# Layer 1's attention: queries and keys stored transposed in DRAM and loaded as stacks of 96 rows, the diagonal cleared by a POOL select

## The chip, the cores and the metric

The kernel runs as one program on one core of one Trainium2 chip. The metric is device time in microseconds. Three runs of the kernel before took 3897.04, 3899.13 and 3908.89 us; the median is 3899.13 us. One more execution was profiled.

## The reference

Four transformer layers work on x (4 batches, 512 tokens, 512 features, float32). Each is an attention block and a feed-forward block, both behind a layer norm and both added to x. The change lies in layer 1's attention (the second of the four), which attends causally over a context with 16 heads of 32 features:

```
qp = q @ Wq.T                                 # q = layernorm(x), 512 -> 512
kv = latent_kv @ Wkv_expand.T                 # context 128 -> 1024
k, v = jnp.split(kv, 2, axis=-1)
scores = einsum('bhqd,bhkd->bhqk', qh, kh) / sqrt(32)
scores = where(tril, scores, finfo.min)
out = einsum('bhqk,bhkd->bhqd', softmax(scores), vh)
return out @ Wout.T
```

## The kernel before

The program is a row of stages, one after the other, each with its own list of work per engine, written out by hand; semaphores tie the lists together. A token tile is 128 tokens, TB = 4 tiles make a batch, S = 512. Every float32 product that must be exact is made of float32r parts: a value is kept as hi (rounded) and lo (the rest), and a product is hi x hi + hi x lo + lo x hi.

Layer 1's attention is three stages.

**Inputs** (`stage_norm` with `tokens`, `stage_project` "q1", `stage_keys_values`, joined in one room). The norm writes x normed, token by token, into `q_g`. Keys and values are made for all 16 token tiles (6 products of 128x512 each, L1893), evacuated by ACT and DVE into `k_g` and `v_g`, then the queries: POOL copies a tile, PE turns it (L1774), 12 products (L1784), DVE puts the result back in `q_g`. The context's hi and lo parts are stored to DRAM as `k_hi` and `k_lo` for the later layers (L1876).

**Attention** (`stage_attend`, here with 2 heads of 32). It runs over GROUPS = 32 groups, each one batch and two heads; a group's turn is a slot. A slot has 8 pairs n of a token tile and a head. POOL builds, for each head, a stack of columns (hi, lo, hi of q; hi, hi, lo of k; L988 to L1018), PE turns the stacks by matrix transposes (`turn_q`, `turn_k`, `turn_max`, all L1100), ACT and DVE move them out of PSUM. A score is then one product of depth 96 (L1132), to which a second product adds the causal mask on the diagonal tile (L1135); DVE takes the row maximum (L1325). The maxima, as hi and lo, are written into the query stack, which is turned a second time. The transposed score, now minus its maximum, is a product of depth 98 (L1146) with a mask product (L1149), ACT takes the exponential (L1296), and PE multiplies it by the values (L1163). In slot s PE interleaves the transposed scores of group s, the scores of group s + 2 and the stacks of group s + 3.

SP has one task in this stage, `clear_slots` (L2689, L2690): it writes zeros over two DRAM buffers that the next block scatters into (4 MB and 12 MB) and over one row of a third.

**Output** (`stage_project` "o1"): as for the queries, and adds to x.

Layers 2 and 3 use `stage_attend_shared` (4 heads of 16). Its slots do by DMA what layer 1 does on PE: SP loads a group's stacks from transposed tensors in DRAM (12 DMAs, L1491 and L1494), sends the maxima to DRAM (`tops`, L1499) and reads them back into the stack's last two rows (4 DMAs, L1510):

```
            def slot(s, place, j, ahead):
                if ahead >= 1:
                    send_max(place + 1, s + 1)
                if ahead >= 3:
                    if not is_first(s):
                        sp.wait_ge(scoredT, PAIRS * s)
                    load(place + 3, j)
                if ahead >= 1:
                    put_max(place + 1, s + 1)
```

Of the kernel before, what the change touches and what calls it, by code (L numbers as in the profile page):

```python
# [6 lines left out]
ALU = mybir.AluOpType  # L7
# [7 lines left out]
P = 128  # L15
# [213 lines left out]
def stage_norm(k, nm, xT=None, tokens=None, rows=None, joined=None, beside=None, before=None, bank=0):  # L229
# [9 lines left out]
    with stage_room(k, joined) as room:  # L239
# [40 lines left out]
        def _(dve):  # L280
# [34 lines left out]

            measure(0)
# [16 lines left out]
        def _(act):  # L333
# [32 lines left out]

            apply(0, 0)
# [12 lines left out]
        def _(pe):  # L380
            with pe.Fori(0, B) as b:
                for u in range(TB):
# [5 lines left out]
                    mm.then_inc(turned, 1)  # L388

# [508 lines left out]
def stage_attend(k, nm, q_g, k_g, v_g, groups, heads, hd, causal, factor, onto_x=False, beside=None, queries=None):  # L898

    H = heads
    SHARED_KV = H == 4
    W = P // 2 if SHARED_KV else P
    HPS = P // W
    NK = 2 // HPS
    VH = 1 if SHARED_KV else H
    USED = 3 * hd
    OW = P // H  # L920
    PAIRS = H * TB
    HALF = PAIRS // 2
    RING = 2 * H
    SLOTS = 4
    Q_OPS, K_OPS = 4, 6 if SHARED_KV else 3
    MASKED = -1e30


    if SHARED_KV:
        LAST, VALUES, MAX, RES, Q, K = 1, (5, 9, 13), (8, 11), 7, (3, 15), (12,)  # L930
    else:
        LAST, VALUES, MAX, RES, Q, K = 0, (2, 4, 6), (3, 4), 2, (1, 6), (5, 7)
    with stage_room(k) as room:
# [4 lines left out]

        arr = [sb(f"arr{r}", [P, TB, H, W], F32R) for r in range(SLOTS)]
        arr_k = sb("arr_k", [P, TB, 2, W], F32R)  # L940
        qT = [sb(f"qT{r}", [P, 2, S], F32R) for r in range(2)]
        qT_max = [sb(f"qT_max{r}", [P, 2, S], F32R) for r in range(2)]
        kT = [sb(f"kT{r}", [P, 2, S], F32R) for r in range(SLOTS)]
        vals = [sb(f"vals{r}", [P, TB, VH, OW]) for r in range(2)]
        probs = [sb(f"probs{n}", [P, S]) for n in range(RING)]
        resT = sb("resT", [P, S])
        maxima, inv = sb("maxima", [P, TB, H]), sb("inv", [P, TB, H])
        gap = sb("gap", [P, 8])
        result = sb("result", [P, TB, H * hd]) if onto_x else None
        if causal:  # L950
            ident16, mask, maskT = sb("ident16", [P, P], BF16), sb("mask", [P, P], BF16), sb("maskT", [P, P], BF16)
        score, scoreT, res, turn = room.banks[0:2], room.banks[2:4], room.banks[4], [room.tiles(n) for n in (5, 6)]
        (cleared, consts, keys_cleared, stacked_q, stacked_k, turned_q, turned_k0, turned_k1, turned_max, turned_res, moved_q, moved_ka, moved_kb, moved_max,
         res_moved, finished, scored, maxed, max_put, scoredT, exped, valued, vals_kept, inv_made, added) = k.sems(
            ctx, nm, "cleared consts keys_cleared stacked_q stacked_k turned_q turned_k0 turned_k1 turned_max turned_res moved_q moved_ka moved_kb moved_max "
            "res_moved finished scored maxed max_put scoredT exped valued vals_kept inv_made added")
        CONSTS = 6 if causal else 3

        def all_slots(engine, slot):


            slot(0, 0, SLOTS, None)
            rounds = (groups - 1 - SLOTS) // SLOTS
            with engine.Fori(0, rounds) as j:
                for r in range(SLOTS):
                    slot(SLOTS * j + r + 1, (r + 1) % SLOTS, SLOTS, j)
            for s in range(SLOTS * rounds + 1, groups):
                slot(s, s % SLOTS, groups - 1 - s, (s - 1) // SLOTS)
# [4 lines left out]
        def per_head(t, g):  # L973

            return t[:, bass.ds(g, 1), :, :].rearrange("p o t (h d) -> p (o t h) d", d=hd)
# [1926 lines left out]
```

## Time and profile before

| what | us |
|---|---|
| median of three runs | 3899.13 |
| the profiled execution, whole | 3866.58 |
| its span, first to last instruction | 3865.0 |
| inputs of layer 1's attention, 645.0 to 748.6 | 103.6 |
| attention until its first exponential, 748.6 to 779.3 | 30.7 |
| attention from there to its end, 779.3 to 1112.3 | 333.0 |
| output projection, 1112.3 to 1180 | 67.7 |

The profile is of one execution. Times in it count from the span's start. PE is TensorE, PEld its weight load, DVE VectorE, ACT ScalarE, POOL GpSimd, SP SyncE; a q behind a name is the engine's sequencer. PEclk is the granted TensorE clock as a share of 2.4 GHz. In rows, `out<-in` are tiles by the program's names, and a name in square brackets after a time is what ended the engine's idle time before the instruction. In a view of busy time by stretch a row has the stretch, its length, the busy time (and instructions) of PE, PEld, DVE, ACT and POOL, then PEclk, the busy share of the 16 DMA engines and GB/s moved. In a timeline it has the start, the length, the engine and the line.

### The profile page before, as it was taken

What the parts mean: (1) busy time and instruction counts of PE and PEld (TensorE: products, weight loads), DVE (VectorE), ACT (ScalarE), POOL (GpSimd) and SP (SyncE); (2) the same over time, 40 slices, a digit from 0 to 9 for tenths busy, and PEclk for the clock granted to TensorE, in tenths of its full rate; (3) what the DMA queues carried; (4) which work ended last, traced back from release to release, by engine and by line L of the source; (5) the groups of instructions that cost most, each with busy time, mean ns of one, the idle gap of its engine ahead of it and who ended that gap; (6) DMA issues with size and microseconds to landing.
All of it is one profiled execution on the core that took longest, in us unless ns stands there. A gap on an engine that the chain in (4) does not pass through costs nothing. (4 is left out here: it accounts for less than half of the span.)

```text
span 3865.0 us, 62264 instructions
## 1 busy us (share of the span) xinstructions
PE 3227.9 (84%) x16914; PEld 2254.7 (58%) x16918; DVE 2331.7 (60%) x3995; ACT 1878.8 (49%) x3267; POOL 608.3 (16%) x901
## 2 busy tenths in 40 slices
PE   4339996899985399956999789899899589979998
PEld 2127775666663288843333367788777333337886
DVE  6964445455535233347899545566556798965565
ACT  5643333255532155534777633466533477773343
POOL 2420000444420300021000130122111000010000
PEclk7669998999997599976999899999999699989999
DMA  4324444220001333334222252476644322212223
GB/s 145 137 99 137 138 138 130 104 82 0 0 12 54 111 109 103 109 114 153 53 52 53 80 184 93 154 245 238 209 137 128 119 53 52 57 31 80 95 94 115
DMA packets 191373, 405.52 MB, mean 105 GB/s; under 512 B 45893, under 2 KB 46021, under 8 KB 190579
## 3 DMA queue, kind: packets, MB, share of 16 engines
q1 hardware_dynamic: 157906, 287.52, 24.1%
q0 software_dynamic: 22480, 96.23, 7.3%
q10 hardware_dynamic: 10864, 20.45, 1.4%
q8 instruction: 40, 0.66, 0.1%
q14 instruction: 83, 0.67, 0.1%
HBM read 313.37 MB, written 88.08 MB: 104 GB/s over the span
## 5 line engine op out<-in xcount | busy, mean ns | idle before, releaser
L1646 DVE TENSOR_REDUCE at_maxima<-psum 128x1 f32<-128x512 f32 (+1 forms) x768 | 614.0, 861 | 53.8 <-PE psum L1547 52.0
L1625 ACT ACTIVATE at_probs<-psum 128x512 f32<-128x512 f32 x1024 | 528.8, 604 | 234.1 <-PE psum L1563 233.7
L1563 PE MATMUL psum<-at_qT,at_kT 50*128 50x512 f32 x1024 | 385.8, 458 | 90.4 <-ACT at_probs L1625 49.2
L573 PE MATMUL psum<-f_xT_hi,ffn_w_hi 128*128 x1024 | 407.8, 398 | 9.7 <-DVE f_xT_lo L313 2.2
L573 PE MATMUL psum<-f_xT_lo,ffn_w_hi 128*128 x1024 | 406.9, 397 | 0.0
L1563 PEld LDWEIGHTS psum<-at_qT,at_kT 50*128 50x128 f32 x1024 | 174.6, 191 | 385.2 <-ACT at_probs L1625 282.4
L1547 PE MATMUL psum<-at_kT,at_qT 48*128 48x512 f32 x1024 | 388.1, 481 | 9.6 <-DVE at_maxima L1646 7.7
L1576 PE MATMUL psum<-at_probs,at_vals 128*32 128x512 f32 x2048 | 282.4, 623 | 0.0
L590 PE MATMUL psum<-ffn_w_hi,ffn_hid_hi 128*128 128x512 f32 x768 | 269.3, 391 | 1.3 <-ACT ffn_hid_hi L636 1.3
L387 PE MATMUL psum<-ident,n_normed 128*128 128x128 f32 x448 | 94.7, 385 | 196.3 <-ACT n_normed L353 165.0
L478 ACT ACTIVATE ffn_w_hi<-ffn_w_raw 128x512 fp32r<-128x512 f32 x262 | 161.6, 633 | 158.8 <-PE psum L595 100.1
L573 PEld LDWEIGHTS psum<-f_xT_hi,ffn_w_hi 128*128 128x128 f32 x1024 | 194.6, 190 | 57.0 <-issue 12.1
L486 DVE TENSOR_TENSOR ffn_w_lo<-ffn_w_raw,ffn_w_hi 128x512 fp32r<-128x512 f32 x262 | 176.8, 687 | 77.6 <-ACT ffn_w_hi L478 77.5
L573 PEld LDWEIGHTS psum<-f_xT_lo,ffn_w_hi 128*128 128x128 f32 x1024 | 194.5, 190 | 44.6
L1325 DVE TENSOR_REDUCE at_maxima<-psum 128x1 f32<-128x128 f32 (+3 forms) x256 | 122.8, 490 | 142.6 <-PE psum L1135 138.8
L595 PE MATMUL psum<-ffn_w_hi,ffn_hid_lo 128*128 128x512 f32 x768 | 205.3, 389 | 0.0
L573 PE MATMUL psum<-f_xT_hi,ffn_w_lo 128*128 x512 | 202.9, 396 | 0.0
L387 PEld LDWEIGHTS psum<-ident,n_normed 128*128 128x128 f32 x448 | 77.9, 201 | 212.9 <-issue 147.1
L592 PE MATMUL psum<-ffn_w_lo,ffn_hid_hi 128*128 128x512 f32 x512 | 199.5, 390 | 0.0
L1547 PEld LDWEIGHTS psum<-at_kT,at_qT 48*128 48x128 f32 x1024 | 176.5, 196 | 28.2 <-DVE at_maxima L1646 22.6
L676 DVE TENSOR_TENSOR n_normed<-n_normed,psum 128x512 f32<-128x512 f32 (+1 forms) x88 | 60.5, 687 | 205.1 <-ACT n_normed L633 204.7
L1296 ACT ACTIVATE at_probs<-psum 128x512 f32<-128x512 f32 (+3 forms) x256 | 112.0, 439 | 136.8 <-PE psum L1149 136.5
(396 smaller groups left out, 7245.5 us busy)
## 6 DMA issues: line engine op xcount, KB each, us to landing
ffn_w_raw<-in_stream SPq DMA_DIRECT2D x262, 256.0 KB, 2.8
ffn_w_hi<-quantized SPq DMA_DIRECT2D x66, 512.0 KB, 3.5
ffn_w_hi<-quantized SPq DMA_DIRECT2D x65, 256.0 KB
at_qT<-q_hi SPq DMA_DIRECT2D x256, 64.0 KB, 2.2
ffn2a_w_raw<-in_shared2a SPq DMA_DIRECT2D x26, 512.0 KB, 3.6
ffn2b_w_raw<-in_shared2b SPq DMA_DIRECT2D x26, 512.0 KB, 3.6
qz_raw<-in_stream SPq DMA_DIRECT2D x17, 768.0 KB, 4.2
quantized<-qz_quant POOLq DMA_DIRECT2D x16, 768.0 KB, 3.5
```

The costliest lines, as they stand in the source:

```text
L387: mm = pe.transpose(turned_ps[u][:, c, :], normed[u][:, c * P:(c + 1) * P], k.ident[:, :])
L478: act.activation(hi[slot][:, :], raw[slot][:, :], ACT.Copy).then_inc(made, 1)
L486: dve.tensor_tensor(lo[slot][:, :], raw[slot][:, :], hi[slot][:, :].bitcast(F32), ALU.subtract).then_inc(made, 1)
L573: mm = pe.matmul(hid_ps[h][s][0:n, :], wt[s][:, w], xt[:, c, bass.ds(b * S, S)], start=(c == 0 and i == 0), stop=(c == DC - 1 and i == len ...
L590: pe.matmul(out[t][:, :], hid_hi[s][0:n, tok], w2_hi[s][0:n, :], start=first, stop=False)
L592: pe.matmul(out[t][:, :], hid_hi[s][0:n, tok], w2_lo[s][0:n, :], start=False, stop=False)
L595: mm = pe.matmul(out[t][:, :], hid_lo[s][0:n, t * P:(t + 1) * P], w2_hi[s][0:n, :], start=False, stop=last)
L1547: mm = pe.matmul(score[n % 4][:, :], qT[r][half(par, USED), jj, t * P:(t + 1) * P], kT[r][half(par, USED), :], start=True, stop=True)
L1563: pe.matmul(scoreT[turn_of(n)][:, :], kT[r][half(h % 2, USED + 2), t * P:(t + 1) * P], qT[r][half(h % 2, USED + 2), h // 2, :], start=True ...
L1576: pe.matmul(res[h * OW:(h + 1) * OW, :], vals[place % 2][:, t, :], probs[n % RING][:, :], start=(t == 0), stop=(t == TB - 1), tile_positio ...
L1625: act.activation(probs[n % RING][:, :], scoreT[turn_of(n)][:, :], ACT.Exp, scale=factor).then_inc(exped, 1)
L1646: dve.tensor_reduce(maxima[:, h:h + banks, t], scores, AX.X, ALU.max).then_inc(maxed, 1)
```

## The change

1. `stage_keys_values` and `stage_attend` are gone. `stage_causal_inputs` takes their place at the front: inside the norm's own lists (the new argument `woven`) it turns the normed x, makes q and k transposed (features down, tokens across), splits each into hi and lo, and stores them to DRAM: `q_hi`, `q_lo`, `k1_hi`, `k1_lo` (256 KB a piece) and the values, padded with their column of ones, to `values1` (512 KB a token tile).
2. `stage_attend_causal` is built as `stage_attend_shared` is. Per group SP loads six blocks of 32 rows (128 KB each) into stacks of 96 rows, and the values (256 KB): 7 DMAs; the maxima go by DRAM in one DMA out and 2 back. The loads of group s + 3 wait until the products with the values of group s - 1 are done.
3. The stack transposes (q, k and the second time for the maxima) and POOL's stack building are gone. The mask product stays for the scores; for the transposed scores it is replaced by a POOL select that zeroes the exponential's diagonal tile above the diagonal; the products with the values wait for it.
4. The products with the values run in two clusters per slot, after n = 3 (tiles 2 and 3 of the group before) and after n = 6 (tiles 0 and 1).
5. `clear_slots` is issued from ACT at the head of its list, and SP waits for it at its own end.
6. `of_batch` orders the groups batch by batch.

```diff
-            stage_attend(k, "at1", q_g, k_g, v_g, GROUPS, 2, HEAD1, True, 1.0 / np.sqrt(HEAD1), beside=clear_slots)
+            stage_causal_inputs(k, "n2", dram["wq1"], dram["wkv1"], dram["ctxT"], (scratch["q_hi"], scratch["q_lo"]), ...)
+            stage_attend_causal(k, "at1", ..., clear_slots, slots_cleared)

 # stage_causal_inputs
+            def pe(pe, turn, x_made, x_before):
+                def times_kv(b, c):
+                    i = DC * b + c
+                    if i > 0:
+                        pe.wait_ge(k_hi, i)
+                        pe.wait_ge(k_lo, i)
+                    for m, (w, x) in enumerate(((0, 0), (0, 1), (1, 0))):
+                        mm = pe.matmul(kv_ps[0][:, :], wkv[w][:, c * P:(c + 1) * P], cT[b % 2][x][:, :], start=(m == 0), stop=(m == 2))
+                    mm.then_inc(k_product, 1)
...
+                for c in range(DC):
+                    times_kv(0, c)
+                turn(0)
+                turn(1)
+                pe.wait_ge(wq_hi, 1)
+                pe.wait_ge(wq_lo, 1)
+                for b in range(B):
+                    for c in range(DC):
+                        times_q(b, c)
+                        if b + 1 < B:
+                            times_kv(b + 1, c)
+                    if b + 2 < B:
+                        turn(b + 2)
+            def act(act, apply, move):
...
+                act.wait_ge(kv_landed, DMA)
+                act.activation(wkv[0][:, :], kv_raw[:, :], ACT.Copy).then_inc(wkv_hi, 1)
+                part_context(0)
+                apply(0)
+                part_context(1)
+                act.wait_ge(q_landed, DMA)
+                act.activation(wq[0][:, :, :], q_raw[:, :, :], ACT.Copy).then_inc(wq_hi, 1)
+                for c in range(DC):
+                    take_kv(0, c)
+                move(0)
+                apply(1)
+                move(1)
+                apply(2)

 # stage_attend_causal
+            def load(place, j):
+                b, n = batch_piece(place, j)
+                r, tokens = place % SLOTS, bass.ds(b * S, S)
+                for tile, (hi, lo), order in ((qT[r], q_parts, (0, 1, 0)), (kT[r], k_parts, (0, 0, 1))):
+                    for i, src in enumerate((hi, lo)[o] for o in order):
+                        rows = src[n * H * HD:(n + 1) * H * HD, tokens].rearrange("(h d) t -> d h t", h=H)
+                        sp.dma_start(tile[i * HD:(i + 1) * HD, :, :].bitcast(F32), rows).then_inc(landed[r], DMA)
+                rows = values[tokens, n * P:(n + 1) * P].rearrange("(t p) f -> p t f", p=P)
+                sp.dma_start(vals[r][:, :, :, :].rearrange("p t h o -> p t (h o)"), rows).then_inc(landed[r], DMA)
+            def slot(s, place, j, ahead):
+                if ahead >= 1:
+                    send_max(place + 1, s + 1)
+                if ahead >= 3:
+                    if not is_first(s):
+                        sp.wait_ge(valued, RING + PAIRS * s)
+                    load(place + 3, j)
+                if ahead >= 1:
+                    put_max(place + 1, s + 1)
 # PE
+            def scores_T(g, place, j, n):
+                if n == 0:
+                    pe.wait_ge(put[r], PUTS * DMA * (use(place, j) + 1))
...
+            def slot(s, place, j, ahead):
+                first = is_first(s)
+                for n in range(PAIRS):
+                    scores_T(s, place, j, n)
+                    if ahead >= 2:
+                        scores(s + 2, place + 2, j, n)
+                    if n == LAST and not first:
+                        results(s - 1, place + 3, 2)
+                        results(s - 1, place + 3, 3)
+                    if n == FIRST:
+                        results(s, place, 0)
+                        results(s, place, 1)
+                    if n == RES and not first:
+                        turn_results()
 # ACT
+            clear_slots(act)
+            act.sem_inc(exped, 2)
 # POOL
+                for n in range(PAIRS):
+                    pool.wait_ge(exped, 2 + PAIRS * s + n + 1)
+                    pool.tensor_tensor(gap[:, n:n + 1], k.ones[:, 0:1], k.ones[:, 0:1], ALU.mult)
+                    pool.affine_select(out=probs[n][:, 0:P], in_=probs[n][:, 0:P], compare_op=ALU.is_ge, fill=0.0, base=0,
+                                       pattern=[[1, P]], channel_multiplier=-1).then_inc(selected, 1)
```

Here LAST = 3, FIRST = 6, RES = 6, RING = 8, SLOTS = 4, PUTS = 2. `keys_cleared`, four DVE memsets, comes before the first load.

## Rows read from the trace of the kernel before

**Rows 1.** Busy time by stretch: inputs, attention's start, attention to its end.
```profile
645.00:748.60 103.60, 76.46 (x352) 61.33 (x352) 51.39 (x99) 36.16 (x55) 27.77 (x41) 0.86 0.13 48
748.60:779.30 30.70, 18.04 (x93) 14.14 (x93) 10.66 (x23) 7.77 (x13) 25.43 (x58) 0.72 1.00 371
779.30:1112.30 333.00, 329.17 (x2342) 219.85 (x2340) 177.85 (x426) 195.16 (x437) 137.57 (x310) 1.00 0.04 17
```
**Rows 2.** Timeline, one slot of layer 1's attention: start us, length, engine, line.
```profile
940.17 0.65 PE L1100 MATMUL psum<-ident,at_resT 128*128 128x128 f32 x4
...
940.58 0.42 PE L1146 MATMUL psum<-at_qT_max,at_kT 128*128 128x384 f32 x1
...
940.85 0.23 PE L1149 MATMUL psum<-at_maskT,at_ident 128*128 128x128 bf16 x1
...
944.88 0.65 PE L1163 MATMUL psum<-at_probs,at_vals 128*64 128x256 f32 x4
...
946.81 0.47 PE L1146 MATMUL psum<-at_qT_max,at_kT 128*128 128x512 f32 x1
...
947.13 0.23 PE L1149 MATMUL psum<-at_maskT,at_ident 128*128 128x128 bf16 x1
...
947.17 0.30 PE L1132 MATMUL psum<-at_kT,at_qT 128*128 128x128 f32 x1
...
947.48 0.44 PE L1163 MATMUL psum<-at_probs,at_vals 128*64 128x128 f32 x4
...
950.73 0.66 PE L1100 MATMUL psum<-ident,at_resT 128*128 128x128 f32 x4
```
**Rows 3.** Timeline of SP's queue in layer 2's attention, end of one slot and the next.
```profile
1892.68 2.54 SPq L1510 DMA_DIRECT2D at_qT<-tops  x4
...
1897.49 0.35 SPq L1499 DMA_DIRECT2D tops<-at_across  x1
1898.04 0.34 SPq L1491 DMA_DIRECT2D at_qT<-q_hi  x1
...
1903.20 0.37 SPq L1494 DMA_DIRECT2D at_kT<-k_lo  x1
1903.69 2.56 SPq L1510 DMA_DIRECT2D at_qT<-tops  x4
```
**Rows 4.** Timeline of PE where the slot of Rows 3 begins.
```profile
1896.65 0.49 PE L1563 MATMUL psum<-at_qT,at_kT 50*128 50x512 f32 x1 [0.41 <-DMA at_qT<-tops]
```
**Rows 5.** Timeline of SP's queue at the start of layer 1's attention.
```profile
753.08 32.38 SPq L2690 DMA_DIRECT2D answers<-zeros  x1
```
**Rows 6.** Timeline, inputs' first product, attention's first score, table load and exponential.
```profile
669.43 0.77 PE L1893 MATMUL psum<-kv_w_hi,kv_c_hi 128*128 128x512 f32 x1 [29.25 <-DVE kv_c_lo L1930]
...
761.00 0.48 PE L1132 MATMUL psum<-at_kT,at_qT 128*128 128x128 f32 x1 [2.25 <-POOL at_maskT L1047]
...
776.88 1.28 ACT L1296 ACT_TABLE_LOAD   x1
779.27 1.14 ACT L1296 ACTIVATE at_probs<-psum 128x512 f32<-128x512 f32 x2 [1.10 <-PE psum L1149]
```
**Rows 7.** Timeline of PE, a score of 512 columns at the lower clock.
```profile
762.38 0.78 PE L1132 MATMUL psum<-at_kT,at_qT 128*128 128x512 f32 x1
762.96 0.33 PE L1135 MATMUL psum<-at_mask,at_ident 128*128 128x128 bf16 x1
```
**Rows 8.** Busy time by stretch around idle times of PE of 1.82 and 1.56 us.
```profile
134.60:138.00 3.40, 1.58 (x6) 0.78 (x6) 3.22 (x5) 2.90 (x4) 0.00 (x0) 1.00 0.62 175
138.00:141.40 3.40, 2.81 (x7) 0.95 (x5) 3.33 (x4) 0.86 (x1) 0.23 (x1) 1.00 0.50 201
1908.80:1912.20 3.40, 1.83 (x16) 0.59 (x12) 3.06 (x7) 1.98 (x4) 0.00 (x0) 1.00 0.20 39
1912.20:1919.00 6.80, 6.80 (x30) 2.83 (x26) 3.10 (x5) 3.08 (x7) 0.37 (x2) 0.50 0.30 74
```
**Rows 9.** DMA issues: count, size, median us from issue to landing.
```profile
q_lo<-at_xT_lo SPq DMA_DIRECT2D x8, 1024.0 KB, 8.9
```

More of the change, by code:

```diff
@@ L388, in _ @@
                     mm.then_inc(turned, 1)
+            if woven is not None:
+                woven.pe(pe, turn, low, TB)
+                return
+            with pe.Fori(0, B) as b:
+                turn(b)
     return (low, TB + NT), normed, [(sem, COPIES) for sem in copied]
@@ L937, in sb @@
             return k.sb(ctx, f"{nm}_{name}", shape, dt)
[L939 to L944, printed above, removed]
+        xT = [sb(f"xT_{part}", [P, DC, N], F32R) for part in ("hi", "lo")]
@@ L953, in stage_attend @@
[L953 to L956, printed above, removed]
@@ L957, in stage_attend @@
-        CONSTS = 6 if causal else 3
-        def all_slots(engine, slot):
[L962 to L968, printed above, removed]
+        maxima, inv = sb("maxima", [P, H, TB]), sb("inv", [P, TB, H])
@@ new lines, in use, with batch_piece, tile_head, turn_of @@
+        def use(place, j):
+            return (ROUND // SLOTS) * j + place // SLOTS
+        def batch_piece(place, j):
+            return j + place // ROUND, place % ROUND
+        def tile_head(n):
+            return TB - 1 - n // H, n % H
+        def turn_of(n):
+            return (n if n <= RES else n + 1) % TURNS
+        @block.vector
+        def _(dve):
+            for r in range(SLOTS):
+                dve.memset(kT[r][USED:USED + 2, :, :].bitcast(F32), -1.0).then_inc(keys_cleared, 1)
@@ L1202, in _ @@
-            pe.wait_ge(maxed, 2 + 2 * PAIRS)
-            def slot(s, ring, ahead, piece):
+                    scores(g, g, 0, n)
+            def slot(s, place, j, ahead):
                 first = is_first(s)
-                one, two, three = ((ring + d) % SLOTS for d in (1, 2, 3))
-                behind = min(2, ahead)
                 for n in range(PAIRS):
-                    scores_T(s, ring, n)
+                    scores_T(s, place, j, n)
                     if ahead >= 2:
-                        scores(s + 2, two, n)
+                        scores(s + 2, place + 2, j, n)
@@ L1309, in _, with slot @@
-            all_slots(act, slot)
-            move_res(groups - 1)
+                    act.activation(probs[n][:, 0:width], scoreT[turn_of(n)][:, 0:width], ACT.Exp, scale=factor).then_inc(exped, 1)
+                    if n == MOVE and not is_first(s):
+                        move_res(s - 1)
+            all_slots(act, slot)
+            move_res(GROUPS - 1)
+        @block.gpsimd
+        def _(pool):
+            def slot(s, place, j, ahead):
+                for n in range(PAIRS):
[3 more added lines that the diff above has]
+                                       pattern=[[1, P]], channel_multiplier=-1).then_inc(selected, 1)
+            all_slots(pool, slot)
@@ L1378, in slot @@
-                    if n == min(K[-1] + 1, PAIRS - 1) and ahead >= 3:
-                        move_k(s + 3, three)
+                        maximum(s + 2, n)
+                    if n == RES and not is_first(s):
+                        finish(s - 1)
             all_slots(dve, slot)
-            finish(groups - 1)
+            finish(GROUPS - 1)
 def stage_attend_shared(k, nm, ctx_g, q_hi, q_lo, k_hi, k_lo, tops, factor, queries):
```

721 lines of the change are left out of this document (308 added, 413 removed).

## The prediction

> **What bounds the kernel now.** I first read the stretches of layer 1's attention [rows 1]. From the first exponential to the end, 333.0 us, PE is busy for 329.2 at the upper clock level (PEclk 1.00), ACT for 195, DVE for 178, POOL for 138, and the DMA engines for 4%. So PE bounds this stretch. The timeline then gives the period of a slot: the transposes of the results start at 940.17 and again at 950.73, so 10.56 us [rows 2], and the starts of neighbouring PE instructions give the price of each kind. The other two stretches are not bound by PE: the inputs have 27 us of PE idle, of which 24.4 pass before the first product at 669.43 [rows 1, 6], and the attention's first 30.7 us are a start-up chain, in which SP's clearing of the DRAM buffers fills the DMA engines (371 GB/s, share 1.00) and disturbs nobody [rows 1]. Last I read SP's queue in layer 2's attention, since the new stage is built like it [rows 3, 4].
>
> **The change part by part.** All sums are made in the profiled execution's time, 3866.6 us, which is 32.5 below the median of the runs; the difference found is added to 3899.1.
>
> *Slots, what PE loses.* Six blocks of four stack transposes go, each about as long as the block of the results, 0.41 (940.17 to 940.58), so 2.46; eight mask products go at 0.04 (947.13 to 947.17), so 0.32 [rows 2]. Two clusters of value products instead of four save perhaps 0.2. PE's work per slot falls from 10.56 to about 7.6. ACT loses five moves and DVE one; both were below PE and stay there. POOL gets eight selects; the nearest row is the stack building they replace, which kept POOL busy for 138 of 333 us [rows 1], 4.3 a slot. Select and filler together would need more than 0.95 us a pair to reach 7.6; I take under half of that and no cost.
>
> *Slots, what is late next.* This is the step that decides. The loads of group s + 3 wait on SP for the products of group s - 1, which PE finishes after its fourth pair in slot s, and behind these seven loads SP still has to issue the two DMAs that bring the maxima of group s + 1, on which the first instruction of slot s + 1 waits. Step by step from the slot's start:
> - PE to the fourth pair: two pairs at 512 columns and two at 384. A score product costs 0.32 at 512 (946.81 to 947.13) and 0.27 at 384 (940.58 to 940.85), two to a pair, and 0.05 for the mask: 2 x 0.69 + 2 x 0.59 = 2.56. The value products at 256 and 128 columns, 0.65 and 0.44 long, with 0.1 to drain: 1.2 [rows 2]. Together 3.75, and 0.1 for SP to wake: 3.85.
> - SP's issues: in layer 2 twelve loads start between 1898.04 and 1903.20, 0.47 apart; the first put of the maxima follows 0.49 after the last load, and four puts take 2.56, 0.64 apart [rows 3]. Seven loads and two puts: the last put starts at 3.85 + 6 x 0.47 + 0.49 + 0.64 = 7.8.
> - Landing: one slot earlier the four puts started at 1892.68, so the last at about 1894.6, and PE's wait for it ended at 1896.65 [rows 3, 4]: 2.0.
> The next slot starts at 9.8 us. PE, with 7.6 of work, now idles for 2.2 us at every slot's end. The size of a load (128 KB against 64 and 32) I count at nothing: 1.05 MB per slot is 107 GB/s, and the clearing moved 371 [rows 1]. As a check, the same chain with 12 loads and 4 puts, and 0.8 from slot start to the send (1896.65 to 1897.49), gives 0.8 + 0.55 + 5.16 + 0.49 + 1.92 + 2.0 = 10.9 for layer 2, where PE is found waiting for exactly these puts.
>
> *The clock.* An idle time of 2.2 us in each 9.8 is long enough to bring PE to its lower level. In this trace 1.82 us idle before 136.56 left PEclk at 1.00 in the next stretch; 1.56 us idle before 1910.87 was followed by 6.8 us at 0.50, the level of 1.2 GHz [rows 8]. At that level a 512-column score takes 0.58 instead of 0.32 (762.38 to 762.96) [rows 7]. The shortest low stretches in the trace are about 3.4 us long; one that falls on the first four pairs, which head the chain, adds 3.4 x (1 - 0.32 / 0.58) = 1.5 to 1.6 us. Bounds: 0 (never low) and 1.6 in every slot (period 11.4). I take three slots in four, +1.2: a period of 11.0.
>
> *Slots, the sum.* After the first exponential: the rest of slot 0, whose loads came early, 5.5; 28 slots with loads at 11.0, 308; then one of 7.6, two without scores at 5.3, and 3 at the end: 334.7. Before: 333.0. So +1.7, where PE alone would have given -93.
>
> *Start of the attention.* The clearing is now issued by ACT, ahead of everything in its list. On SP its last issue began at 753.08 and took 32.38 us, until 785.46, because the transfers before it were not through [rows 5]. ACT would be held as long, 36.9 us from 748.6, and longer, since SP's loads of four groups, 4 x 1.05 MB, now share the DMA engines: at the clearing's 371 GB/s [rows 1], 11.3 us more. With the table load of 1.28 [rows 6] the first exponential comes at 49.5 us, instead of 30.7. What SP, PE and DVE do meanwhile (loads, two groups of scores, the first maxima, which by the old pace from first score to first exponential, 761.0 to 779.3, are ready at about 26) hides behind it. +18.8, bounds -5 (ACT not held at all) and +30 (below).
>
> *Inputs.* The same 288 products (192 for q, 96 for k and v) and 64 transposes, about 73 us of PE. The first product starts some 17 us earlier, because the 512 KB of kv weights are loaded first. But the first batch's four steps then run in a chain with ACT and DVE, which also have the q weights, two norms and two splits to do, and PE reaches full pace only at about 37. From there 246 products at 0.23 and 32 transposes at 0.1 take 60, and the last copy, split and store 4 to 5 (2.0 for the landing): 102 against 103.6, -1.6. The cover to watch is the stores: 1.57 MB per step of 18 products (4.1 us) is 380 GB/s, and the clearing reached 371 [rows 1]. If stores go at the pace of two 1 MB stores in 8.9 us, less 2 for the landing, a step takes 5.2 us [rows 9], and twelve steps cost +13. I take -1.6, bounds -8 and +11 (13 less 1.6). The output projection and everything later are unchanged.
>
> *Sum:* -1.6 + 18.8 + 1.7 = +18.9; 3899.1 + 18.9 = **3918 us**.
>
> At the start of the attention the trace shows an issue of 32.38 us for one row [rows 5]. The Trainium skill, page "DMA: Bandwidth & Descriptors", section "Issuing engines are not separate DMA queues", says that issuing from several engines saves only the sequencer's time to initiate, "which is usually small relative to the DMA itself". By that rule ACT loses about a microsecond, and the sum becomes rival 2's 3895; I go by the row. The same page's section "Queues, rings and completion order" says that a DMA engine goes round the queue rows it has work for; by that SP's loads are not stuck behind ACT's clearing, which speaks against rival 3. No row here shows two such queues at once.
>
> **Rivals.**
> 1. *The clock holds* (ends on the other side). The idle time of 2.2 us at each slot's end leaves PE at the upper level, as 1.82 us did in rows 8. The period is 9.8: 26.7 + 28 x 9.8 = 301, so -31.9 in place of +1.7, total -14.7: 3884, faster. It decides below a period of 10.3, that is, if fewer than one slot in three is hit. Against it: rows 8, second pair.
> 2. *ACT is not held.* The first exponential comes at 26 instead of 49.5: -23.5, 3895, no change. Against it: rows 5.
> 3. *SP's loads queue behind the clearing.* The first load starts only when the last clearing issue is through, at 36.9, and the first exponential comes some 24 later, at 61: +11.5, 3930.
> 4. *The loads are early enough and PE stays the bound.* 26.7 + 28 x 7.6 = 240, -93: 3823. For it: PE's idle time behind the puts in layer 2 is only 0.41 [rows 4]. Against it: the SP chain is a sum of seven and two issues with a landing, each read from a row, and cannot fit into 7.6.
>
> **How the numbers follow.** Forecast 0.42, its own range 3903 to 3936; rival 1, 0.18; rival 2, 0.15; rival 3, 0.12; rival 4, 0.08; 0.05 for inputs held up by their stores (3931). A measurement of this kernel tells about 0.3%, 12 us, from no change. Faster by more: rival 4, two thirds of rival 1, and the part of rival 2 in which the clock also holds (3861): 0.27. Within: the rest of rival 1, most of rival 2, and the lower end of the forecast: 0.23. Slower: 0.50. The range 3870 to 3942 leaves out rival 4 and the sums in which two bad ends meet.
>
> **What would show it.** The starts of layer 1's exponentials 9.5 to 11.5 us apart per group, with PE's idle time in front of the first transposed score ended by the DMA that reads `tops`; SP's queue busy without a break from the end of the fourth pair to the last put; PEclk below 1 (about 0.8) over the attention. A PE issue pattern without idle time and a period near 7.6 would prove rival 4. An ACT queue row of 30 to 45 us at the attention's start shows the held ACT; if it is short, rival 2; if SP's first load waits with it, rival 3. The inputs' stretch should stay within 96 to 115 us. The forecast is wrong if the attention's period is below 9.5 or the first exponential comes before 40.

## The result, and the profile after

The changed kernel takes 3943.19 us (median of 4 runs, 3936.15 to 3951.42) against 3898.09 for the kernel before on the same chip: ratio 1.0112, 95% interval 1.0084 to 1.014, some 45 us slower. The forecast was slower, 3918 us; the time lies 1 us above the range of 3870 to 3942.

The three stretches of [rows 1], in the trace of after: inputs, attention until its first exponential, attention from there to its end. Columns as there.

```profile
645.00:747.10 102.10, 79.18 (x352) 63.67 (x352) 48.96 (x98) 52.17 (x86) 5.71 (x13) 0.88 0.79 293
747.10:796.80 49.70, 9.48 (x34) 6.34 (x34) 11.88 (x26) 1.33 (x2) 0.96 (x5) 0.50 1.03 383
796.80:1154.70 357.90, 293.04 (x1375) 168.88 (x1374) 145.95 (x394) 122.77 (x288) 110.13 (x512) 0.75 0.35 90
```

Against [rows 1] the inputs take 1.5 us less, the start 19.0 more and the slots 24.9 more: together 42.4, nearly all of the 45. The last row shows three changes: 967 fewer PE instructions than the 2342 before, PE busy for 293 of 358 us instead of 329 of 333, and PEclk 0.75 instead of 1.00. The work did shrink. PE now waits between slots, and does part of what is left at the lower of its two clock levels (PEclk 0.50, 1.2 GHz; the upper is 1.00, 2.4 GHz). (The spans of the two profiles differ by 84 us. Half of that lies in later, unchanged stages, and the profiled execution of before was 32 us under its median; so only this stage is compared.)

**The slots.** PE in after, a slot at the lower clock level, one at the upper, and the beginning of the next; then SP's queue over the same time. A name in square brackets is what ended the idle time before the instruction.

```profile
955.54 0.80 PE L1302 MATMUL psum<-at_qT,at_kT 98*128 98x512 f32 x1 [3.41 <-DMA at_qT<-tops]
...
959.68 1.55 PE L1313 MATMUL psum<-at_probs,at_vals 128*64 128x256 f32 x8
...
968.47 0.50 PE L1302 MATMUL psum<-at_qT,at_kT 98*128 98x512 f32 x1 [0.47 <-DMA at_qT<-tops]
...
970.77 0.87 PE L1313 MATMUL psum<-at_probs,at_vals 128*64 128x256 f32 x8
...
978.49 0.80 PE L1302 MATMUL psum<-at_qT,at_kT 98*128 98x512 f32 x1 [3.19 <-DMA at_qT<-tops]
```

```profile
961.45 0.33 SPq L1241 DMA_DIRECT2D at_qT<-q_hi  x1
...
964.83 1.29 SPq L1257 DMA_DIRECT2D at_qT<-tops  x2
969.34 0.36 SPq L1248 DMA_DIRECT2D tops<-at_across  x1
971.86 0.33 SPq L1241 DMA_DIRECT2D at_qT<-q_hi  x1
...
974.72 0.40 SPq L1243 DMA_DIRECT2D at_vals<-values  x1
975.24 1.29 SPq L1257 DMA_DIRECT2D at_qT<-tops  x2
```

The slot at 968.47 is the predicted chain: value products of the slot before until 971.6, seven loads from 971.86, two puts from 975.24, landed at 978.49: 10.02 us. The slot at 955.54 is the same chain behind a slower head: its products end at 961.2, 5.7 us in instead of 3.2, and the slot takes 12.93. The mean period of slots 1 to 28 is 11.59 us. In 13 of these 28 slots the head runs at the upper level, and they take 10.38 on the mean (9.9 to 10.7); the other 15, whose heads run wholly or mostly at the lower level, take 12.61. The two kinds mostly alternate. The low clock covers 178 of 358 us, most stretches 10.2 us long. The sum of PE's waits for the puts, in the trace from 830 to 1130:

```profile
  PE psum L1302: 56.3, 24
```

**The start.** ACT, SP and PE in after, until the first exponential.

```profile
747.20 4.81 ACTq L2642 DMA_DIRECT2D gathered<-zeros  x2
752.04 39.34 ACTq L2643 DMA_DIRECT2D answers<-zeros  x1
791.54 1.28 ACT L1366 ACT_TABLE_LOAD   x1 [48.94 <-issue]
796.75 0.60 ACT L1366 ACTIVATE at_probs<-psum 128x512 f32<-128x512 f32 x1 [3.93 <-PE psum L1302]
```

```profile
751.63 0.34 SPq L1241 DMA_DIRECT2D at_qT<-q_hi  x1
752.03 1.22 SPq L1241 DMA_DIRECT2D at_qT<-q_lo  x1
...
779.21 1.30 SPq L1248 DMA_DIRECT2D tops<-at_across  x1
787.77 1.47 SPq L1257 DMA_DIRECT2D at_qT<-tops  x2
```

```profile
795.92 0.79 PE L1302 MATMUL psum<-at_qT,at_kT 98*128 98x512 f32 x1 [13.64 <-DMA at_qT<-tops]
```

ACT is held for 39.34 us, as forecast. But the exponential's own wait, 3.93 us on PE, says that ACT was ready first, at 792.8. PE had waited 13.64 us for the put. On SP 21 loads took 27.6 us (1.3 each, not 0.47), the maxima's send landed after 8.5 us, and the put after 8.1. So a second chain, through SP and the full DMA engines, ended 3 us later than the one that the forecast priced.

### The profile page after: what moved, and what is told of

It reads as the page before. It is cut to its first block and busy times, and to the rows that moved or that the text cites. A ratio compares the mean times of both kernels' runs of the same rounds, so it can differ in the third digit from the quotient of the medians.

```text
span 3949.5 us, 60203 instructions
## 1 busy us (share of the span) xinstructions
PE 3208.8 (81%) x15894; PEld 2206.5 (56%) x15894; DVE 2297.0 (58%) x3966; ACT 1816.2 (46%) x3138; POOL 532.6 (13%) x1022
## 5 line engine op out<-in xcount | busy, mean ns | idle before, releaser
L1615 PE MATMUL psum<-at_qT,at_kT 50*128 50x512 f32 x1024 | 389.7, 463 | 91.7 <-ACT at_probs L1677 49.3
L393 PE MATMUL psum<-ident,n_normed 128*128 128x128 f32 x512 | 103.4, 372 | 199.4 <-ACT n_normed L356 158.7
L393 PEld LDWEIGHTS psum<-ident,n_normed 128*128 128x128 f32 x512 | 85.9, 195 | 217.0 <-issue 146.6
L1394 DVE TENSOR_REDUCE at_maxima<-psum 128x1 f32<-128x512 f32 (+3 forms) x256 | 118.9, 487 | 149.0 <-PE psum L1290 146.3
```

Source lines behind the costliest of these rows:

```text
L393: mm = pe.transpose(turned_ps[u][:, c, :], normed[u][:, c * P:(c + 1) * P], k.ident[:, :])
L1615: pe.matmul(scoreT[turn_of(n)][:, :], kT[r][half(h % 2, USED + 2), t * P:(t + 1) * P], qT[r][half(h % 2, USED + 2), h // 2, :], start=True ...
```

## The experiments

In the table, "start" is from VectorE's first instruction of the stage to the first exponential (for the changed kernel 49.3 us; counted from 747.10, as above, 49.7), "slots" from there to the stage's last instruction, "period" the mean length of slots 1 to 28, "low" the time of the slots at the lower clock level; all from the profiled execution, in us. The ratios are to the kernel before, with their intervals. The slots of one and the same program differ between executions by some 10 us, as the first three kernels show, whose slots have the same code.

| kernel | ratio | start | slots | period | low |
|---|---|---|---|---|---|
| after | 1.0112 (1.0084 to 1.014) | 49.3 | 357.9 | 11.59 | 178 |
| row_first | 1.0129 (1.0095 to 1.0164) | 48.0 | 368.4 | 11.89 | 196 |
| clear_late | 1.0071 (1.0044 to 1.0099) | 25.0 | 368.4 | 12.11 | 199 |
| ring8 | 1.0053 (1.003 to 1.0077) | 51.8 | 340.7 | 11.10 | 152 |
| fill | 1.0100 (1.0063 to 1.0136) | 48.4 | 349.5 | 11.37 | 135 |
| fill12 | 1.0061 (1.0031 to 1.009) | 50.7 | 324.4 | 10.41 | 9.5 |
| last1 | 1.0033 (1.0012 to 1.0053) | 47.4 | 326.7 | 10.38 | 146 |
| five_loads | 1.0038 (1.0021 to 1.0055) | 49.3 | 314.8 | 10.16 | 143 |
| select2 | 1.0178 (1.015 to 1.0206) | 47.6 | 363.8 | 11.72 | 174 |
| deep_late | 0.9849 (0.9828 to 0.987) | 29.1 | 278.8 | 8.76 | 79 |
| early_late | 0.9845 (0.9819 to 0.9872) | 29.2 | 278.6 | 8.72 | 89 |
| early_fill | 0.9836 (0.9813 to 0.9859) | 30.0 | 278.3 | 8.75 | 40 |
| order | 0.9719 (0.9689 to 0.975) | 29.8 | 233.0 | 7.23 | 24 |

### Which chain sets the start: row_first

```
         def clear_slots(act):
+            act.dma_start(scratch["answers1"][N:N + 1, :], zeros[0:1, :]).then_inc(slots_cleared, DMA)
             for name in ("gathered1", "gathered2"):
                 ...
-            act.dma_start(scratch["answers1"][N:N + 1, :], zeros[0:1, :]).then_inc(slots_cleared, DMA)
```

> The changed kernel with the answers row's transfer issued before the two large ones of the clearing, so that ScalarE has nothing left to issue behind 12 MB. Theory A (the first exponential waits for the maxima's way through HBM: in the trace of after the put lands at 795.9 and ScalarE was ready at 792.8): ScalarE is free some 39 us earlier, yet the first exponential stays 47 to 51 us after the stage's start and the time is that of the changed kernel, ratio 1.008 to 1.014. Theory B (the prediction's: ScalarE's held list sets the first exponential): it comes 26 to 32 us after the start, some 20 us are gained, ratio 1.004 to 1.008. Theory C: the second large transfer is held instead, ScalarE ready at about 792 again, and nothing is told apart.

ACT's queue and list in this kernel:

```profile
745.91 0.54 ACTq L2640 DMA_DIRECT2D answers<-zeros  x1
746.49 4.78 ACTq L2643 DMA_DIRECT2D gathered<-zeros  x2
751.43 1.28 ACT L1366 ACT_TABLE_LOAD   x1 [10.11 <-issue]
794.21 0.60 ACT L1366 ACTIVATE at_probs<-psum 128x512 f32<-128x512 f32 x1 [41.50 <-PE psum L1302]
```

This is theory A. The 39 us hold is gone, ACT sits ready for 41.5 us, and the first exponential comes 48.0 us after the start, against 49.3. The held list cost nothing.

### What the clearing costs there: clear_late

```
             all_slots(sp, slot)                    # attention, SP
-            sp.wait_ge(slots_cleared, 3 * DMA)
 ...
-            clear_slots(act)                       # attention, ACT
             act.sem_inc(exped, 2)
 ...
             sp.dma_start(raw[:, :, :], weights).then_inc(landed, DMA)   # output stage, SP
+            if clear is not None:
+                sp.wait_ge(landed, DMA)
+                clear(sp)
+                sp.wait_ge(cleared, 3 * DMA)
```

> The changed kernel with the whole clearing issued by SyncE in the output stage behind the attention, after its weights have landed. Theory A (the clearing makes every issue of SyncE 1.2 to 1.7 us and every landing 6 to 9 us): 21 loads at 0.47 us, then the maxima out and back in 2 + 1.3 + 2 us: the first exponential 19 to 23 us after the stage's start in place of 49.7, some 28 us gained, ratio 1.002 to 1.006; the slots behind it keep their 11.6 us. Rival: the output stage, or SyncE's list in it, pays for the clearing what the start wins: ratio 1.009 to 1.014.

SP's queue, first load, last load of group 2, and the maxima out and back:

```profile
754.15 0.34 SPq L1241 DMA_DIRECT2D at_qT<-q_hi  x1
...
763.62 0.43 SPq L1243 DMA_DIRECT2D at_vals<-values  x1
767.26 0.35 SPq L1248 DMA_DIRECT2D tops<-at_across  x1
771.38 1.43 SPq L1257 DMA_DIRECT2D at_qT<-tops  x2
```

The 21 loads now take 9.9 us instead of 27.6, the send 4.1 instead of 8.5, and the first exponential comes at 25.0: 24.3 us won, against 28 expected. The start confirms theory A in kind, but it is later than the 19 to 23 us expected, and the ratio, 1.0071, lies between what theory A and the rival gave; its interval overlaps the changed kernel's. The profiled execution had slots 10.5 us longer than after's, whose code is the same. The output stage hides the clearing: it takes 67.5 us here, with the DMA engines at 264 GB/s, 67.8 in deep_late, and 67.3 in after, which clears nothing there.

### Whether PE's idle time brings the low clock: fill and fill12

```
                 if n == 0:
+                    if not is_first(g) and fill:          # fill: slots that still have scores to make
+                        pe.wait_ge(maxed, PAIRS * (g + 2) + 1)
+                        for _ in range(6):                # fill12: 12
+                            pe.matmul(score[0][:, 0:S], kT[r][0:USED, 0, 0:P], kT[r][0:USED, 0, :], start=True, stop=True)
                     pe.wait_ge(put[r], PUTS * DMA * (use(place, j) + 1))
```

> The changed kernel with six matmuls of 96x512 whose product nobody reads, put by TensorE ahead of its wait for the maxima in slots 1 to 29 (about 1.8 us at the upper clock, in an idle time of 3.2). It tells whether the low stretches come from TensorE's idle time. Theory A: the granted clock stays up in the slots, the period falls from 11.6 to 9.9 to 10.4, 35 to 47 us gained, ratio 0.999 to 1.003. Rival (the clock falls by itself for half of the slots): the added work comes on top in every low slot, period 13 or more, ratio 1.018 or more.

> The changed kernel with twelve matmuls nobody reads ahead of the wait for the maxima, in place of the six that left gaps of 2 us in every second slot and 134.8 us of low clock. Twelve come to some 3 us at the upper clock. Theory A (an idle time of TensorE of about 2 us is what the low stretches follow): no gap over 0.8 us is left, the clock stays at 1.00 through the slots as in the kernel before, the period is 9.9 to 10.3 us without alternation, the slots take some 295 us instead of 358, ratio 0.993 to 0.999. Rival: low stretches go on without idle time, each now costing 6 us of added work: period 13 or more, ratio over 1.018.

With six, PE in `fill`, the instruction that begins a slot, then two stretches (the view of [rows 8]):

```profile
863.13 0.79 PE L1306 MATMUL psum<-at_qT,at_kT 98*128 98x512 f32 x1 [2.27 <-DMA at_qT<-tops]
```

```profile
852.00:863.00 11.00, 8.37 (x51) 5.08 (x50) 4.79 (x14) 3.69 (x9) 3.40 (x16) 1.00 0.39 101
863.00:873.20 10.20, 10.07 (x35) 5.69 (x37) 3.64 (x7) 3.71 (x8) 3.04 (x14) 0.50 0.21 59
```

An idle time of 2.27 us at the upper level, and then 10.2 us at 0.50, the level of 1.2 GHz, although PE is busy for 10.07 of them. In the whole of the slots there are 14 gaps of 1.7 to 2.3 us and 14 low stretches behind them. With twelve, no gap is over 1.2 us, and the stretch of the slots reads:

```profile
796.20:1120.60 324.40, 300.68 (x1723) 192.47 (x1722) 139.40 (x394) 118.09 (x288) 108.19 (x512) 0.99 0.39 98
```

348 more matmuls that nobody reads, and the slots are 33.5 us shorter than after's, with PEclk 0.99 instead of 0.75. That is shown, then: without the idle time there are no low stretches, and their cost is in the slots. Six were too few, and the ratio expected for them was missed. For fill12 the mechanism came as expected and the size did not: ratio 1.0061 instead of 0.993 to 0.999, slots 324 instead of 295, since the first and last slots take 33 us, more than was counted, and the period was 10.41. The times moved by less than the slots of the two profiled executions, by some 20 us.

fill12 also gives the chain's own price, since all its slots run at the upper level: 10.41, not 9.8. What is longer is the landing of the puts. Two puts in fill12 and PE's wait for them, then the same in early_late (below), where the puts stand ahead of the slot's loads:

```profile
992.69 1.29 SPq L1257 DMA_DIRECT2D at_qT<-tops  x2
996.41 0.50 PE L1306 MATMUL psum<-at_qT,at_kT 98*128 98x512 f32 x1 [0.87 <-DMA at_qT<-tops]
```

```profile
910.12 1.29 SPq L1258 DMA_DIRECT2D at_qT<-tops  x2
912.70 0.50 PE L1304 MATMUL psum<-at_qT,at_kT 98*128 98x512 f32 x1 [1.06 <-DMA at_qT<-tops]
```

From the second put's start to PE's first product it is 3.05 us behind seven loads (2.95 on the mean of fill12's slots, 2.9 in after), and 1.9 where the puts come first.

### What the chain is made of: last1, five_loads, select2

```
-    FIRST, LAST, MOVE, RES = 6, 3, 3, 6
+    FIRST, LAST, MOVE, RES = 6, 1, 3, 6        # last1
```

> The changed kernel with the last value products of the slot before placed behind the second transposed score product instead of the fourth, so that the loads' wait ends earlier. Theory A (the chain value products, seven issues, two puts, landing sets the period): at the upper clock the products end some 1.1 us earlier, at the lower some 2.2: period 11.6 to 9.8 to 10.6, ratio 1.000 to 1.005. Rival (the sum of the maxima's way, or selects not ready, is last): period within 0.3 of 11.6 and ratio 1.009 to 1.014.

```
                     for i, src in enumerate((hi, lo)[o] for o in order):
+                        if i not in kept:              # five_loads: (1, 2) from group 4 on
+                            continue
```

> The changed kernel without the first of the three row blocks of q and of k in all slots from the fifth on (stale rows are used in their place; two of seven loads and 262 KB of 1.05 MB less per slot). Theory A (SyncE's issues are in the chain): two issues of 0.47 us less, period 0.9 us shorter at least, 10.2 to 10.7, ratio 1.003 to 1.007, and less idle time for TensorE, so perhaps fewer low stretches. Rival (only landings count, the issues are hidden): period within 0.3 of 11.6.

```
                     pool.wait_ge(exped, 2 + PAIRS * s + n + 1)
+                    pool.tensor_tensor(gap[:, n:n + 1], k.ones[:, 0:1], k.ones[:, 0:1], ALU.mult)
+                    pool.affine_select(out=probs[n][:, 0:P], in_=probs[n][:, 0:P], ...).then_inc(twice, 1)
+                    pool.wait_ge(twice, PAIRS * s + n + 1)
                     pool.tensor_tensor(gap[:, n:n + 1], k.ones[:, 0:1], k.ones[:, 0:1], ALU.mult)
                     pool.affine_select(out=probs[n][:, 0:P], in_=probs[n][:, 0:P], ...).then_inc(selected, 1)
```

> The changed kernel with every select on GpSimd done twice, the second behind a wait for the first and a filler of its own: 0.48 us more for each of eight tiles in a slot. Theory A (the select lies beside TensorE's other work and is not in the chain): period within 0.3 of 11.6, ratio 1.008 to 1.015. Rival (exponential, select, value products are in the chain that ends in the next slot's start): value products wait for the last selects, 0.5 to 2 us more a slot, ratio 1.018 or more.

last1: period 10.38, ratio 1.0033: the head of the chain, as theory A had it.

five_loads leaves two of seven loads out, so its scores are wrong and it serves as a measurement only. Its upper-clock slots take 9.1 us on the mean where after's take 10.4, and the period is 10.16, ratio 1.0038. From the first load to the last put it is 3.1 us instead of 4.1, so SP's issues stand in the chain at the full 0.47 us each. The landing also falls, from 2.9 to 2.4, with a quarter fewer bytes ahead of the puts.

select2: POOL's busy time goes from 110 to 215 us and the period stays (11.72), but the ratio of 1.0178 lies between what the two theories gave, its interval just clear of the changed kernel's. About 4 us of this are seen: the last two slots take 6.4 and 11.6 us instead of 5.6 and 8.4. The rest is open. In the steady slots PE waits as in after; that the select is in no chain there is likely, and not shown.

### Opening the chain: ring8, deep_late

```
-    RING, SLOTS = PAIRS, 4
+    RING, SLOTS, STACKS = PAIRS, 4, 8          # qT, kT, vals, landed, put: eight each; tops stays at four
 ...
                 if ahead >= 1:
                     send_max(place + 1, s + 1)
+                    put_max(place + 1, s + 1)
-                if ahead >= 3:
+                if ahead >= AHEAD:                  # ring8: 3, deep_late: 5
                     if not is_first(s):
-                        sp.wait_ge(valued, RING + PAIRS * s)
-                    load(place + 3, j)
-                if ahead >= 1:
-                    put_max(place + 1, s + 1)
+                        sp.wait_ge(valued, RING + PAIRS * (s - 1))
+                    load(place + AHEAD, j)
```

> The changed kernel with eight buffers for each of the stacks and the values in place of four, so that a slot's loads do not wait for the slot before, and with the maxima's put issued ahead of the loads. Theory A (the period is SyncE's chain: value products, seven issues, two puts, landing): the chain opens, TensorE sets the period with its 7.0 us of work at the upper clock, 7.0 to 8.0 us in place of 11.6, TensorE does not idle so the clock stays up; 100 to 125 us gained, ratio 0.979 to 0.986. Theory B (the low clock comes whatever TensorE does): TensorE's work is 12.4 us in a low slot, so the mean stays near 10, ratio 0.998 to 1.003. Theory C (exponential, select and value products are the chain): period 10 or more with the clock up.

Half refuted: the period is 11.10 and the ratio 1.0053. Slots alternate between 6.6 to 7.5 us, PE's own pace, and 12.6 to 17. PE where a long one begins:

```profile
994.78 0.79 PE L1289 MATMUL psum<-at_kT,at_qT 96*128 96x512 f32 x1 [4.42 <-DMA at_vals<-values]
```

```profile
994.00:1007.70 13.70, 12.89 (x55) 7.52 (x55) 5.65 (x15) 4.97 (x11) 3.80 (x18) 0.63 0.34 78
```

Eight buffers were free, but the loads were still issued only three groups ahead, behind the put. At PE's new pace they were late, and PE then ran the next slot at the lower clock. So deep_late has them five ahead (those of groups 3 and 4 behind the first put), and clear_late's edit, which takes the clearing out of the way.

> Two repairs at once: the clearing in the output stage, and eight buffers with loads issued five slots ahead instead of three, behind the maxima's put. In the run with eight buffers and loads three slots ahead, periods alternated between 6.8 us (TensorE's own work) and some 15 (TensorE waits 4.4 us for the values' landing and then runs 10 to 13.7 us at the low clock). Theory A (the late landing is the only idle time left, and the low clock follows it): period 6.8 to 8.5 us, first exponential 25 us after the stage's start, the stage 155 to 165 us shorter than the changed kernel's, of which some 40 had been lost: ratio 0.975 to 0.985. Theory B (the maxima's way out and back, 1.7 + 3.2 + 1.3 + 2 = 8.2 us from a slot's start, leaves over 1 us of idle time in each slot and the clock falls again): period 10 to 11, ratio 0.993 to 1.000.

Ratio 0.9849, faster than the kernel before. The period, 8.76, is just above theory A's range, and start and slots together are 99 us shorter than after's, not 155 to 165. Behind the first slot 13 gaps of 1.0 to 2.2 us remain, and 79 us of low clock in all. Only 7 of the 13 have a low stretch right behind them: a gap of 2.11 us that ends at 869.95 is followed by 9.3 us at PEclk 1.00, one of 1.52 that ends at 878.3 by a low stretch. So the length of a single gap does not settle whether the clock falls.

### The last wait: early_late, early_fill, order

early_late makes the scores of slot s + 2 one step earlier, and VectorE turns their maxima at the end of slot s:

```
-                    if ahead >= 2:
-                        scores(s + 2, place + 2, j, n)
+                    for m in {0: (0, 1), PAIRS - 1: ()}.get(n, (n + 1,)):
+                        if ahead >= 2:
+                            scores(s + 2, place + 2, j, m)
 ...
+                if ahead >= 2:
+                    split_maxima(s + 2, place + 2)      # at the end of VectorE's slot
```

> The kernel with the clearing in the output stage and loads five slots ahead, with the score products of the slot after next one step earlier in each slot and VectorE's splitting and turning of their maxima at the end of the slot instead of the start of the next, so that the maxima's way out of and back into SBUF starts before the slot does. In the run before it, periods were 8.76 us on the mean, with 13 gaps of 1 to 2.2 us and 78.7 us of low clock. Theory A (the maxima's way is what is last now): the gaps close, the period falls to 7.0 to 7.8 us, low clock under 30 us, some 28 x 1.3 = 36 us gained: ratio 0.973 to 0.980. Rival (landings of the loads, or the table of exponentials on ScalarE, are last): period 8.3 or more, ratio 0.983 to 0.987.

> The same with three matmuls nobody reads ahead of each slot's wait for the maxima, 0.75 us at the upper clock. Theory A (idle time starts low stretches, and a low stretch costs more than the fill): if gaps of 1 us or more are left in the kernel without them, low clock goes to near none and the period to 7.6 to 7.9: ratio 0.973 to 0.979, not slower than without. If no such gap is left, the fill only costs: 28 x 0.7 = 20 us more than without.

Both missed. For the first, period and ratio (8.72, 0.9845) are the rival's, though not for its reasons; early_fill has 8.75 and 0.9836. SP's queue in early_late shows why:

```profile
901.60 1.28 SPq L1258 DMA_DIRECT2D at_qT<-tops  x2
903.16 0.34 SPq L1242 DMA_DIRECT2D at_qT<-q_hi  x1
...
906.54 0.43 SPq L1249 DMA_DIRECT2D tops<-at_across  x1
910.12 1.29 SPq L1258 DMA_DIRECT2D at_qT<-tops  x2
```

Put, loads, send, and then, 3.6 us after the send's start, the next put: SP does nothing in between but wait for its own send to land behind 1.05 MB of loads. Put to put it is a loop of 8.5 us inside SP's own list, which no earlier maximum and no fill can shorten. The fill halved the low time (89 to 40 us) and gained nothing in the slots, since the loop does not pass through PE. order lets the loads stand between send and put again (and puts the loads of slots 3 and 4 behind the first slot's put):

```
                 if ahead >= 1:
                     send_max(place + 1, s + 1)
-                    put_max(place + 1, s + 1)
                 if ahead >= AHEAD:
                     ...
                     load(place + AHEAD, j)
+                if ahead >= 1:
+                    put_max(place + 1, s + 1)
```

> The kernel with the earlier maxima once more, with SyncE's list reordered: in the slots a maxima's send, then the seven loads, then the put (in the first slot send, put, and the loads of slots 3 to 5 behind them). In the run before, the put stood first, so each slot's put waited 3.6 us for its own send's landing and the loads only came after it: 1.29 + 0.25 + 3.3 + 0.43 + 3.6 = 8.8 us, the period seen. Theory A (SyncE's list, with the send's way standing in it, is the period): the landing passes under the loads' issues, 0.43 + 3.3 + 1.3 us of list and 2.2 of landing = 7.2 us from the end of the slot before: period 7.0 to 7.8, few gaps and under 40 us of low clock, 28 x 1.3 = 36 us less than the 8.72 us of before, and some 8 from the first two slots: ratio 0.971 to 0.977. Rival (something else, such as the landing of puts behind the loads' bytes, holds 8.5): ratio 0.982 to 0.986.

```profile
778.50:1011.50 233.00, 221.24 (x1375) 133.30 (x1374) 140.81 (x394) 117.08 (x288) 108.21 (x512) 0.95 0.56 135
```

```profile
901.30 0.37 SPq L1249 DMA_DIRECT2D tops<-at_across  x1
901.97 0.33 SPq L1242 DMA_DIRECT2D at_qT<-q_hi  x1
...
905.33 1.30 SPq L1258 DMA_DIRECT2D at_qT<-tops  x2
907.99 0.37 SPq L1249 DMA_DIRECT2D tops<-at_across  x1
```

As theory A had it: the period is 7.23, PE is busy for 221 of 233, one gap over 0.7 us is left behind the first slot (6.6 us, in the second), and the kernel takes 3786.99 us against 3896.78: ratio 0.9719. From the fourth slot on the period is 6.6 to 7.4 us, and that is no longer SP's loop, but PE's own work. SP has 1.4 us to spare before the send at 907.99, and PE hardly waits:

```profile
820.00:1000.00 180.00, 177.10 (x1159) 108.37 (x1158) 120.66 (x340) 97.34 (x240) 89.73 (x426) 1.00 0.56 138
```

The slots take 233 us, where the prediction's rival 4 had 240 and the kernel before 333. This version beats both kernels. The work that the change saves is worth about 100 us in the slots; the changed kernel lost it, and more, to SP's chain (most of it) and to the clock (33.5 us by fill12).

## Why the prediction was right or wrong

- *What bounds, direction.* Right: with PE's work cut, SP's chain through value products, seven loads and two puts ends last, and PE's wait ends on the puts.
- *PE's work, 7.6.* Slightly high: 7.0 in the slot at 968.47, 6.6 to 6.7 in order.
- *The chain, 9.8.* The path was right, the size was not. This is the first term that failed: the landing of the puts, taken as 2.0 us from layer 2, and the size of the loads ahead of them, which the prediction counted at nothing. The slot at 968.47, 10.02, is one of the shortest. The 13 upper-clock slots take 10.38 on the mean and fill12's 10.41: head 3.4 instead of 3.85, from the first load to the last put 4.1 instead of 3.95, landing 2.9 instead of 2.0. Five loads gave a landing of 2.4, puts ahead of the loads 1.9; that the bytes ahead of the puts make the difference is likely, but no run changed their size alone. Times 28, the 0.6 us are the 17 us that the steady slots took beyond the forecast's 308. five_loads and last1 confirm that head and issues stand in the chain.
- *The clock, +1.2, at most 1.6.* The sum was right by luck. 11.59 against fill12's 10.41 is +1.2 a slot, as forecast, but by two errors that cancel: a slot that was hit cost 2.2 us (12.61 against 10.38) and not 1.6, since the stretches were mostly 10.2 us long and covered the whole head, not 3.4; and 15 slots in 28 were hit, not three in four. The upper bound of 11.4 for the period did not hold. [rows 8] held a stretch of 6.8 us that could have been taken.
- *First and last slots, 26.7.* The second term that failed: they took 33.4. Slot 0 took 8.8 instead of 5.5, nearly all of it at the lower level (PEclk 0.50 until 804.2). Slot 29 took 10.7 instead of 7.6, since a low stretch, 1128.5 to 1138.7, lay on it; in fill12, where the clock was up, it took 6.7. 17 + 7 are the 23 us by which the slots were forecast too short.
- *Start, +18.8.* The number was right (49.7 against 49.5) by luck, for the reason was not. ACT was held about as forecast (its table load was through 45.7 us after the start), but row_first shows that this cost nothing. The step's other half failed: what SP, PE and DVE do meanwhile was taken to "be ready at about 26" and to hide behind ACT; it was ready at 48.8. The clearing's load on the DMA engines was priced on ACT's issue alone, and not on the 21 issues of SP and the maxima's way out and back beside it. The prediction had read from [rows 1] that the clearing disturbs nobody, but in those 30.7 us no other engine issued a DMA that it could have disturbed.
- *Rival 2 and the rules beside it.* ACT's issue was 39.34 us, and rival 2's result would not have come even without it, as row_first shows. The Trainium skill's rule in "DMA: Bandwidth & Descriptors", section "Issuing engines are not separate DMA queues", that the initiating time is usually small against the transfer, does not describe this issue; the 0.54 us of row_first's small issue ahead of the large ones agrees with it. The Trainium skill's rule in the same page's section "Queues, rings and completion order", that a DMA engine goes round the rows that have work, agrees with SP's loads landing in the middle of the clearing, at a price: 8.5 us instead of 4.1 for the send.
- *Rival 3* was right in part: SP's loads did suffer, by 18 us, yet were not stuck behind the clearing. *Rival 1* failed: the clock did not hold. *Rival 4* was not this kernel, but the last one of the experiments, order.
- *Inputs, -1.6.* Right: -1.5, the first product at 651.45 instead of 669.43 [rows 6], and at 293 GB/s only ACT ever waited for a store, 3.4 us in all.

## What to carry to other kernels

When an edit takes work from the engine that bounds, first write down the loop that comes next, with every issue, wait and landing in the order of its queue. Here SP's chain gave 10.4 us at the upper clock; with more buffers and the loads five slots ahead its loop was 8.5; and with the loads put between send and put it fell below PE's own 6.7, and only that let the saving through. Read a small DMA's landing from a case with as many bytes ahead of it: this term was 0.9 us a slot too small here. Price the clock's answer to new idle time with long low stretches rather than the shortest in sight, and price a bulk transfer on every small DMA beside it, not only on its own issuer. If a sum of terms comes out right, look at each term before trusting the account. If two chains end close together, a right number says nothing about the reason: take one of them away.

## What the runs showed of the hardware that was not expected

- A DMA issue of one row took 39.34 us behind two large ones, whose own issues took 4.81 us together; ahead of them it took 0.54 us, and nobody was held.
- While those 16 MB moved (383 GB/s), the issues of another engine's DMAs went from 0.47 to 1.3 us each.
- In fill, PE ran at the lower level for 10.2 us after an idle time of 2.27 us although it was busy for 99% of them. Idle times of up to 1.2 us in fill12 were followed by no low stretch; of 13 of 1.0 to 2.2 us in deep_late, 7 were. Unused matmuls in the idle time made the slots 33.5 us shorter.
- A small send landed 3.6 us after its start when it stood right behind a slot's loads (early_late), and 1.4 in half of after's slots. The last put landed after 2.9 us behind seven loads, 2.4 behind five, and 1.9 ahead of them.
